# Convolution block, 32 images on one core: where the pixel load and load 10 stand in the DMA queue, and how the last four halves are stored

**Profiler page.** The page is one execution under the profiler, slowest core; times in us unless marked ns, Lnnn a source line. Parts: engine busy times, 40 slices in busy tenths (PEclk is TensorE's granted clock), DMA queues, the critical chain, the costliest instruction groups (busy, mean ns, idle before and its releaser), DMA issues.

```text
span 737.3 us, 14302 instructions
## 1 busy us (share of the span) xinstructions
PE 627.4 (85%) x5738; PEld 258.7 (35%) x5738; DVE 684.5 (93%) x554; ACT 573.8 (78%) x702; POOL 574.0 (78%) x421
## 2 busy tenths in 40 slices
PE   1787999899999988998888888888888888888993
PEld 0333334333433333333333333333333333333331
DVE  6796999999999999999999999999999999999964
ACT  6875988888888888888877878878788778789630
POOL 6886889888888898877779777788777788798600
PEclk9998999999999999999999999999999999999998
DMA  9997999999999999999999999999999999999987
GB/s 358 422 405 260 381 425 429 423 428 430 429 428 429 430 430 429 428 430 429 430 430 429 430 429 430 429 428 429 430 430 430 428 429 430 417 424 355 426 311 268
DMA packets 31346, 303.53 MB, mean 412 GB/s; under 512 B 6768, under 2 KB 13232, under 8 KB 14128
## 3 DMA queue, kind: packets, MB, share of 16 engines
q1 hardware_dynamic: 31136, 302.48, 98.0%
q10 hardware_dynamic: 144, 0.13, 0.1%
HBM read 151.60 MB, written 150.99 MB: 410 GB/s over the span
## 4 chain that ended last, share of the span: by engine, by line
DVE 40%; DMA 36%; issue 9%; PE 5%; POOL 4%; SPq 4%; ACT 0%; DVEq 0%; POOLq 0%; ACTq 0%
DVE x_sb L510 22%; DMA x_out<-x_sb 17%; DVE strip_max L471 16%; DMA x_sb<-x_in 15%; POOL sums L316 4%; DMA pixels<-x_in 4%; PE c_ps L622 2%; SPq L232 2%; PE ab_ps L582 1%; SPq L234 1%; PE ab_ps L610 1%; DVE tapw L503 1%; PE ab_ps L599 1%; DVE tapsel L498 1%; SPq L250 0%
## 5 line engine op out<-in xcount | busy, mean ns | idle before, releaser
L510 DVE SCALAR_TENSOR_TENSOR x_sb<-c_ps,zbias,x_sb 128x1536 f32<-128x1536 f32 x190 | 342.1, 1801 | 7.0 <-PE c_ps L622 7.0
L471 DVE TENSOR_REDUCE strip_max<-x_sb 128x3 f32<-128x1536 f32 x192 | 332.4, 1735 | 0.3 <-DMA x_sb<-x_in 0.3
L316 POOL TENSOR_TENSOR sums<-sums,x_sb 128x1152 f32<-128x1152 f32 x120 | 317.3, 2644 | 13.2 <-POOL sums L316 0.4
L383 ACT ACTIVATE squares<-x_sb,ref 128x2304 bf16<-128x2304 f32 x128 | 282.6, 2208 | 26.0 <-DMA x_sb<-x_in 24.2
L316 POOL TENSOR_TENSOR sums<-x_sb 128x1152 f32<-128x1152 f32 x60 | 159.8, 2663 | 51.1 <-DMA x_sb<-x_in 51.1
L622 PE MATMUL c_ps<-fields,tapw 32*128 32x384 f32 x1520 | 182.0, 533 | 15.4 <-DVE x_sb L510 14.2
L582 PE MATMUL ab_ps<-x_sb,w_fold 128*32 128x480 f32 (+2 forms) x1536 | 159.2, 541 | 19.9 <-ACT fields L419 18.3
L407 ACT ACTIVATE f_sb<-ab_ps,fbias 128x480 f32<-128x480 f32 (+1 forms) x192 | 117.7, 633 | 63.4 <-PE ab_ps L582 59.0
L599 PE MATMUL ab_ps<-f_sb,stw 128*32 128x392 f32 x1152 | 139.4, 497 | 5.0 <-ACT f_sb L407 5.0
L610 PE MATMUL ab_ps<-s_sb,const_sb 32*128 32x384 f32 x1152 | 136.9, 486 | 7.7 <-ACT s_sb L414 7.7
L610 PEld LDWEIGHTS ab_ps<-s_sb,const_sb 32*128 32x128 f32 x1152 | 72.8, 184 | 63.1 <-ACT s_sb L414 23.8
(11 more groups left out here) (54 smaller groups left out, 225.1 us busy)
## 6 DMA issues: line engine op xcount, KB each, us to landing
x_out<-x_sb SPq DMA_DIRECT2D x60, 2304.0 KB, 27.7
x_sb<-x_in SPq DMA_DIRECT2D x50, 2304.0 KB, 27.9
x_sb<-x_in SPq DMA_DIRECT2D x24, 1152.0 KB, 22.2
x_out<-x_sb SPq DMA_DIRECT2D x12, 768.0 KB, 7.1
x_sb<-x_in SPq DMA_DIRECT2D x6, 768.0 KB, 8.2
const_sb<-const_in SPq DMA_DIRECT2D x1, 352.5 KB, 10.6
const_sb<-const_in ACTq DMA_DIRECT2D x1, 128.0 KB, 4.9
w_sb<-w_in SPq DMA_DIRECT2D x1, 64.0 KB, 10.6
```

The source lines that it names most:

```text
L316: nc.gpsimd.tensor_tensor(to, quarter(h, 0) if j == 1 else to, quarter(h, j), ALU.add).then_inc(summed, 1)
L383: nc.scalar.activation(squares[:], half(h)[:, j * QPIX:(j + 1) * QPIX], ACT.Square, bias=ref[:, m:m + 1], scale=-1.0, accum_out=stats_of(m ...
L471: nc.vector.tensor_reduce(strip_max[:, p, :], blocks, AX.XY, ALU.max).then_inc(maxed, 1)
L510: nc.vector.scalar_tensor_tensor(part, c_banks(h, g)[:, :, 0:GPIX], zbias[:], part, ALU.add, ALU.add).then_inc(c_added, 1)
```

**Starting point.**

| what | value |
|---|---|
| median of 3 runs | 738.66 us (738.36 to 738.93) |
| the profiled execution | 739.15 us, span 737.3 us |
| PE, DVE, ACT, POOL busy | 85%, 93%, 78%, 78% |
| DMA queue q1 | 302.48 MB, 98.0% of 16 engines' span |
| DMA rate in most of the 40 slices | 428 to 430 GB/s |
| slice 3 (55 to 74 us) | 260 GB/s |
| last two slices | 311 and 268 GB/s |
| VectorE idle from 56.48 to 61.33 us, for the matmul of the pixels | 4.85 us |
| last addition ends | 729.2 us |

**Task.**

```python
x = x + _L0_conv_ref(_gn(x), ...)          # _gn: group norm, 32 groups of 4 channels, over each image

def _L0_conv_ref(x, w1, b1, wk, bk, b_adap, w_fuse, b_fuse):
    f = relu(conv1x1(x, w1, b1))                                  # 128 -> 32 channels
    pooled = x.reshape(N, C, 3, H // 3, 3, W // 3).max(axis=(3, 5))
    g = relu(conv1x1(pooled, w1, b1))
    W_dyn = wk[None, None, :, None, None] * g[:, :, None, :, :] + bk[None, None, :, None, None]
    y = grouped 3x3 convolution of f with W_dyn, one group for each image, + b_adap
    return conv1x1(y, w_fuse, b_fuse)                             # 32 -> 128 channels
```

**Change tried.** The load of the pixels is issued behind store 0 and no longer behind load 8, and TensorE uses it in step 4 and no longer in step 2 (`REFS` is 4; image 3's value comes from its loaded half). Load 10 is issued behind store 1 and no longer behind store 0. The branch of half 52 is written in another way. Halves 60 and 61 are each stored as a whole (one transfer of 2304 KB) and no longer by three groups (768 KB each, in runs of 1536 bytes); 62 and 63 stay in groups.

```diff
--- before.py
+++ after.py
@@ -40,7 +40,7 @@
 
 
 GROUPS = 3
-GROUPED = 4
+GROUPED = 2
 GPIX = CPIX // GROUPS
 
 
@@ -56,7 +56,7 @@
 DEEP = 12
 
 
-REFS = 3
+REFS = 4
 
 BOX = TAPS
 KILL = -(2.0 ** 126)
@@ -245,6 +245,10 @@
                 to = dram(out_d, h).rearrange("p (q w) -> p q w", q=CHUNKS)[:, :, g * GPIX:(g + 1) * GPIX]
                 sp.dma_start(to, group(h, g)).then_inc(x_stored[h % SLOTS], 16)
 
+            def load_pixels():
+                with nc.allow_non_contiguous_dma(reason="the first pixel of each image"):
+                    sp.dma_start(pixels[:], x_d.rearrange("n p w -> p n w")[:, :, 0]).then_inc(pixels_loaded, 16)
+
             for h in range(HALVES):
                 for j in range(3):
                     sp.dma_start(strip(h, j), dram(x_d, h)[:, j * SPIX:(j + 1) * SPIX]
@@ -256,23 +260,20 @@
             sp.dma_start(tapsel[:], tapsel_d).then_inc(w_loaded, 16)
             for h in range(HALVES, SLOTS - 1):
                 load(h)
-            with nc.allow_non_contiguous_dma(reason="the first pixel of each image"):
-                sp.dma_start(pixels[:], x_d.rearrange("n p w -> p n w")[:, :, 0]).then_inc(pixels_loaded, 16)
             sp.wait_ge(totalled, HALVES)
             load(SLOTS - 1)
-
 
             for h in range(STEPS - GROUPED):
                 store(h)
                 if h == 0:
-                    load(SLOTS)
-                elif 1 < h < DEEP:
+                    load_pixels()
+                elif h < DEEP:
                     load(h - 1 + SLOTS)
                 elif DEEP < h < STEPS - SLOTS - 2:
                     load(h - 2 + SLOTS)
                 elif h == STEPS - SLOTS - 2:
-                    for i in range(h - 2, STEPS - SLOTS - 2):
-                        load(i + SLOTS)
+                    load(h - 2 + SLOTS)
+                    load(h - 1 + SLOTS)
                 elif STEPS - SLOTS - 2 < h <= STEPS - SLOTS:
                     load(h - 1 + SLOTS)
             for h in range(STEPS - GROUPED, STEPS):
```

**Effect.** Faster: a run takes 0.77% less time than it did.

The changed kernel takes 733.05 us (median of 4 runs, 732.98 to 733.09) against 738.75 us before (738.36 to 738.93): the ratio is 0.9923, with a 95% interval of 0.9906 to 0.9941. That is 5.7 us less, where 3.7 us less was forecast.

A forecast was written before the change was run, and what follows sets the result against it. The prediction took the DMA engines as the limit: 738.7 - 4.0 (hole of load 10) + 0.7 (tail) = 735.4 us, and with a little more from the queue's smoother restart 735.0 us, range 732.8 to 737.3.

The forecast's parts named there:

- the DMA engines set the pace and early losses are paid at the end: Whole run: from 318 us VectorE's chain waits on stores and loads, so early DMA losses return at the end.
- the hole of load 10: At 70 to 76 us: load 10 waits for store 0 ahead of ready store 1; closing this gains 4.0 us.
- the restart of the queue behind it: At 76 to 85 us, below the steady rate before: a smoother restart takes the estimate from 735.4 to 735.0 us.
- the pixels' hole: Early queue: the hole stays at another place; load 9 flows, store 1 is held, pixels land near 70 us.
- VectorE's lost 4.85 us: VectorE's stall at 56.5 us goes as the pixels' use moves to step 4; its lead over DMA grows.
- the tail loses 0.7 us: After 715 us: half 61's whole store, 5.5 us of traffic, lies before half 62's groups and costs 0.7 us.
- no slack takes it up: In the tail: groups move in 2.1 us each, VectorE makes one in 1.7 us, so the 0.7 us stays.

The follow-up runs named there:

- the early part: The changed kernel with GROUPED = 4, so the last four halves stay in groups: the whole change but for the tail; 733.35 us, ratio 0.9929 to the kernel before.
- the tail alone: The kernel before with GROUPED = 2 alone: halves 60 and 61 stored whole, 62 and 63 by groups; 738.45 us, ratio 0.9992.

**Why the prediction was right in its direction and too small in its size.**

**The main cause.** The DMA engines set the pace of this kernel, and before the change there were two holes early on, stretches in which they moved almost no data. At 54 to 58 us they moved 66 GB/s while the pixels, 4096 single values, passed. At 70 to 74 us they moved 73 GB/s: SyncE had issued store 0 and then stood at load 10, which waits for that store, until 73.27 us, so that store 1, long ready, was not in the queue. The kernel became faster because one of these two holes is gone. Either of the two moves does that alone. With load 10 alone put behind store 1 the kernel took 734.19 us against 738.63 us, 4.4 us less. With the pixels alone put behind store 0 (and used two steps later), and load 10 still ahead of store 1, it took 733.85 us, 4.8 us less: the wait for store 0 then falls into the time in which the pixels pass. Both moves together took 733.35 us, 5.3 us of the 5.7 us of the whole change, so their gains do not add up. The other way round, with one further load put straight behind its slot's store, the kernel took 743.59 us against 739.1 us, and a new hole stood in the trace at 86 to 90 us.

**The accounting.** What every kernel moved from 46 to 110 us foretells its time to within 0.7 us. The change by the bytes is 64 us times the difference of rates to the kernel before, divided by the steady 429 GB/s:

| kernel | GB/s from 46 to 110 us | change by the bytes | measured change |
|---|---|---|---|
| before | 359 | | |
| only the pixels' use later | 361 | -0.3 us | +0.4 us |
| only load 10 behind store 1 | 393 | -5.1 us | -4.4 us |
| only the pixels moved | 394 | -5.2 us | -4.8 us |
| the early part | 395 | -5.4 us | -5.3 us |
| the whole change | 396 | -5.5 us | -5.7 us |
| the tail alone | 359 | 0.0 us | -0.65 us |
| one more load behind its store | 332 | +4.0 us | +4.5 us |

**That the DMA engines set the pace and early losses are paid at the end: right.** The load that the chain ends on was issued at 610.95 and not at 616.24 us, and nothing of the gain was given back over 500 us. From 200 to 500 us the kernels before and after both ran at 429 GB/s. In all eight traces VectorE's last addition ends 113.0 us after the issue of this same load, whenever that was. The limit sets in later where fewer bytes are lost early: the chain turns to the stores and loads of whole halves at 318 us before, and at 401 us in the changed kernel.

**That the hole of load 10 costs 4.0 us, and the restart of the queue behind it 0.4 us: right.** With load 10 alone behind store 1 the kernel gained 4.4 us. By the bytes the price comes out higher. Behind the hole the engines ran at 334 GB/s from 74 to 82 us, and with load 10 alone behind store 1 they ran at 424 there. So the hole cost 1.4 MB at 70 to 74 us and 0.7 MB at 74 to 82 us, together 2.1 MB or 5.0 us at 429 GB/s. The slow stretch is 1.7 us of this; the forecast had 0.7 us of it inside its 4.0 and 0.4 us beside it. Why the time fell by 4.4 and not by 5.0 us is open. What the forecast did not see is that the move of the pixels closes this hole too.

The Trainium skill, page "DMA: Bandwidth & Descriptors", section "Anatomy of one DMA — SWDGE (gpsimd) path", says that any wait on a semaphore is made by the issuing sequencer and not by the DMA engines, and that most of a transfer's fixed cost of about 2 us is the receipt of its last write. The figure was fitted there to transfers that GpSimd issues, and the store here is issued by SyncE. The trace agrees in size: the data of store 0 stop near 71 us, and the load that waits for it is issued at 73.27 us.

**That the pixels' hole only moves and keeps its size: not quite.** The forecast had the place and the holding right: load 9 flowed on at 424 GB/s, store 1 was held for 9.28 us in its stead, and the pixels landed at 69.8 us (48.84 + 21.0), ahead of their use at 80.0 us. But both moves without the tail took 733.35 us where load 10 alone took 734.19, so moving the pixels as well is worth 0.8 us, for which the sum had nothing. Over 54 to 82 us the changed kernel moves 356 GB/s, the one with load 10 alone 352, the one before 275. The step from 352 to 356 is 0.1 MB or 0.3 us, so the bytes account for only a part of the 0.8 us. Why the hole is a little cheaper at its new place was not isolated.

**That VectorE's lost 4.85 us would go, and are no term of the sum: right.** With the pixels only used two steps later the stall was gone, VectorE was busy 62.17 of 64 us and not 57.69, and the kernel took 739.0 us, ratio 1.0007 (0.9997 to 1.0016). VectorE merely ran further ahead of loads that came hardly sooner: the chain turned to the stores and loads of whole halves already at 230 us and not at 318, and its last load was issued at 615.95 us and not at 616.24.

**That the tail loses 0.7 us: wrong.** The forecast let the whole store of half 61 lie ahead of the group stores of half 62, with no slack behind the last addition to take up the 0.7 us. The step that failed is "no slack takes it up". The backlog is there: with only the last two halves stored in groups, the full rate lasts until some 734.7 us, 5.1 us behind the last addition, and before only until some 733.6 us, 4.4 us behind it. But the end was not set by the full rate. Before, a share of 0.07 (28 GB/s, about one engine of sixteen) went on from 734 to 736.5 us; with half as many group stores this remnant is over by 736 us. With that change alone the kernel took 738.45 us against 739.1 us, ratio 0.9992 (0.9983 to 1.0001). In its trace and in that of the changed kernel the stretch from the last addition to the end of the span is 7.2 and 7.3 us; in the six traces with twelve group stores it is 7.7 to 8.1 us. The whole change took 733.05 us against 733.35 us for the early part. So this term is most likely a gain of 0.3 to 0.65 us, possibly nothing, and not a loss of 0.7 us. What makes one engine late was not tried.

**The sum.** Forecast: -4.0 for the hole, -0.4 for the restart, +0.7 for the tail, -3.7 us. Measured: -4.4 for load 10, -0.8 for the pixels' place on top of it, -0.3 for the tail, with some 0.1 us between the two sets of runs, -5.7 us (738.75 - 733.05). Taken in the other order it is -4.8 for the pixels and -0.5 for load 10 on top. Of the 2.0 us by which the fall was larger than forecast, 1.0 us comes from the tail, put at a loss, and 0.8 us from the pixels' place, put at nothing; the rest lies within the noise. The rewritten branch at half 52 issues loads 60 and 61 as before, and has no part in it.

**What to carry to other kernels.**

When the DMA engines are the limit, look for stretches without data early in the run, and look in the issuing engine's timeline for what stands ahead of a transfer that was ready. Queue something that is ready, here store 1 or the pixels, between a store and the load that waits for it. Where two changes may close the same hole, run each alone, since their gains need not add up. Price a hole with the slow stretch behind it, against a full rate measured elsewhere in the same trace; and price a stall of another engine only after asking whether the DMA limit hands it back. At the end of a kernel, look at what the last engine does, not at the mean rate.

**What the runs showed of the hardware that was not expected.**

- Behind each hole some 8 us ran at 332 to 341 GB/s in place of 424 to 430, with a DMA share of 0.94 to 1.00: at 58 to 66 and 74 to 82 us before, and at 90 to 98 us once a third hole was made. Where the hole was not there, the stretch ran at 424 to 426. The loss is uneven: behind the hole of the pixels the rate was 424 at 62 to 63 us and then 240 at 63 to 65 us. In the changed kernel the hole ends at 69 us and the slow stretch (346) is again at 74 to 82 us. That it comes with the hole is shown; why the engines need longer for the same bytes is open.
- A transfer of 4096 single values (the pixels, 16 KB) held the next issue on the same queue until about 1 us before it landed: load 9 was issued by 57.46 us with the pixels landing at 58.49 us, and store 1 by 68.51 us with the pixels landing at 69.84 us. The Trainium skill, page "DMA: Bandwidth & Descriptors", section "Specifications", puts the smallest transfer for full rate at 512 bytes. The trace agrees: while the values of 4 bytes pass, the rate is 66 GB/s at 54 to 58 us, and 2 GB/s in the second half of it.
- The last bytes of the kernel before were moved by about one engine of sixteen for 2.5 us, at 28 GB/s, after the others had finished (DMA share 0.07).
